# Order of the first batches' work and of the last loads in an attention and expert kernel

## The edit

In the first batches: VectorE does `keys_next(1)` ahead of `soft(0)`, and `keys_next(2)` ahead of `values(1)`. TensorE does `project(2)` between `out_linear(0)` and `route_in(0)`; for that the first rows of batch 0's routing go to bank 4 in place of bank 6 (`ps_k`), and the attention products of batch 1 wait until these rows have been copied out (`ys_ready`). At the end of the batch loop, SyncE issues the last load of expert weights ahead of the stores of the last batch, and the first seven index loads of the second stage ahead of the last residual load.

```diff
--- before.py
+++ after.py
@@ -198,7 +198,7 @@
         HALF = P + EXPERTS
 
         def rows_of(n):
-            return (ps_k if isinstance(n, int) and n == 0 else ps_s, ps_t)
+            return (bank[4] if isinstance(n, int) and n == 0 else ps_s, ps_t)
 
         def rank_of(f):
             return ps_k if isinstance(f, int) and f == BATCH - 1 else ps_t
@@ -298,7 +298,7 @@
                                  source.rearrange("e (k p) f -> (e k) p f", p=P)[bass.ds(b, 1), :, :]
                                  .rearrange("a p f -> p a f")).then_inc(sem("expert_in"), 16)
 
-            def transfers(b, ahead=True, after=True):
+            def transfers(b, ahead=True, after=True, last=False):
                 if ahead:
                     load_demod(b + 3)
                 store_ys(b)
@@ -306,8 +306,9 @@
                     load_xt(b + 3)
                 if after:
                     store_base(b - 1)
-                load_base(b)
-                load_experts(b)
+                if not last:
+                    load_base(b)
+                    load_experts(b)
 
             load_demod(1)
             load_xt(1)
@@ -318,12 +319,15 @@
             sp.wait_ge(sem("weights_lo"), 3 * SPLITS)
             with sp.Fori(1, BATCH - 3) as b:
                 transfers(b)
-            for b in range(BATCH - 3, BATCH):
+            for b in range(BATCH - 3, BATCH - 1):
                 transfers(b, ahead=False)
+            load_experts(BATCH - 1)
+            transfers(BATCH - 1, ahead=False, last=True)
             sp.wait_ge(sem("list_ready"), 2)
             sp.wait_ge(sem("slots_out"), 16 * TILES * BATCH)
             for u in range(LEAD):
                 load_slots(0, u)
+            load_base(BATCH - 1)
             store_base(BATCH - 1)
             for u in range(LEAD, UNROLL):
                 load_slots(0, u)
@@ -482,6 +486,8 @@
                     wait(pe, "probT_ready", n + 1)
                     wait(pe, "val_ready", n + 1)
                     wait(pe, "o_taken", BT * n)
+                    if isinstance(n, int) and n == 1:
+                        wait(pe, "ys_ready", BT)
                     pe.sem_inc(sem("products_passed"), 1)
                 for r in range(8 * half, 8 * half + 8):
                     for q in range(Q):
@@ -516,7 +522,7 @@
 
                 wait(pe, "yT_ready", n + 1)
                 if isinstance(n, int) and n == 0:
-                    wait(pe, "k_taken", 2)
+                    wait(pe, "o_taken", BT)
                 elif not isinstance(n, int) or n + 1 < BATCH:
                     wait(pe, "s_taken", n + 2)
                 for t, rows_ in enumerate(rows_of(n)):
@@ -588,15 +594,11 @@
                     last = nc.tensor.transpose(bank[0][:, k * P:(k + 1) * P], gat[:, 0, k * P:(k + 1) * P], ident)
                 last.then_inc(sem("rx_done"), 1)
 
-            def period(b, after=True, attend_on=True, gram_on=True, project_on=True, next_rank=False, listing=False,
-                       late_project=False):
+            def period(b, after=True, attend_on=True, gram_on=True, project_on=True, next_rank=False, listing=False):
 
                 n, m = b + 1, b + 2
                 shared_in(b, 0)
                 shared_in(b, 1)
-                if late_project:
-                    wait(pe, "ys_ready", BT)
-                    project(2)
                 if after:
                     shared_out(b - 1, 7)
                 if listing:
@@ -650,10 +652,11 @@
             turn(0)
             gram(1, 1)
             out_linear(0)
+            project(2)
             route_in(0)
             pe.wait_ge(sem("weights_hi"), 3 * SPLITS)
             pe.wait_ge(sem("weights_lo"), 3 * SPLITS)
-            period(0, after=False, late_project=True)
+            period(0, after=False)
             with pe.Fori(1, BATCH - 3) as b:
                 period(b)
             period(BATCH - 3, project_on=False)
@@ -1249,8 +1252,8 @@
             keys(0)
             keys_turn(0)
             values(0)
+            keys_next(1)
             soft(0)
-            keys_next(1)
             soft_scale(0)
             soft_turn(0)
             keys(1)
@@ -1258,8 +1261,8 @@
             mod_out(0)
             values_turn(0, 0)
             values_turn(0, 1)
+            keys_next(2)
             values(1)
-            keys_next(2)
             highest(0)
             y_low(0)
             choose(0)
```

## The program it belongs to

```python
def modulated_linear(x, s, aff_w, aff_b, w, b):
    style = s @ aff_w.T + aff_b
    w_mod = w[None] * style[:, None, :]
    w_mod = w_mod * rsqrt(sum(w_mod * w_mod, axis=2) + EPS)[:, :, None]
    return einsum('bni,boi->bno', x, w_mod) + b
kx = modulated_linear(x, s, k_aff_w, k_aff_b, k_w, k_b)      # q = k = v
q = k = v = kx.reshape(B, N, 16, 16)
scores = einsum('bnhd,bnjd->bnhj', q, k) / 4                 # heads against heads of one token
out = einsum('bnhj,bnjd->bnhd', softmax(scores), v).reshape(B, N, F)
h = modulated_linear(out, s, o_aff_w, o_aff_b, o_w, o_b)
logits = h @ router_w.T                                      # 16 experts, the best one is taken
score = sigmoid(max(logits))
e = argmax(logits)
gate, up = split(score * h @ gate_up_proj[e])
routed = (up * silu(gate)) @ down_proj[e]
shared = (silu(h @ shared_gate_w.T) * (h @ shared_up_w.T)) @ shared_down_w.T
return x + shared + routed
```

## Baseline

| | |
|---|---|
| median of 3 runs | 1186.26 us (1184.83 to 1188.8) |
| the profiled execution, its own time | 1178.87 us |
| span of the profiled execution | 1176.9 us |
| PE busy | 1118.3 us (95%) |
| DVE busy | 776.7 us (66%) |
| ACT busy | 637.7 us (54%) |
| POOL busy | 258.9 us (22%) |
| PE busy in 16 to 62 us | 26.38 of 46 us |
| PE busy in 62 to 70 us, granted clock | 5.81 of 8 us, 0.79 |
| PE busy in 70 to 98 us, granted clock | 28.00 of 28 us, 1.00 |
| PE busy in 928 to 945 us, granted clock | 10.78 of 17 us, 0.80 |
| chain that ended last | PE 80%, issue 6%, DMA 6%, POOL 4%, DVE 2%, ACT 1% |

### One profiled run, no edit

The page is one execution under the profiler, slowest core; times in us unless marked ns, Lnnn a source line. Parts: engine busy times, 40 slices in busy tenths (PEclk is TensorE's granted clock), DMA queues, the critical chain, the costliest instruction groups (busy, mean ns, idle before and its releaser), DMA issues.

```text
span 1176.9 us, 49303 instructions
## 1 busy us (share of the span) xinstructions
PE 1118.3 (95%) x19065; PEld 1032.2 (88%) x19066; DVE 776.7 (66%) x1901; ACT 637.7 (54%) x1328; POOL 258.9 (22%) x251
## 2 busy tenths in 40 slices
PE   4589999999999999999999999999999799999996
PEld 3489999999999999999999999999999777888884
DVE  4556666666666666666666666666655488888884
ACT  1445555555555555555555555555555366677663
POOL 0500000000000000000000000000000377777775
PEclk9999999999999999999999999999999899999998
DMA  5012211222221112212223222221111244444441
GB/s 192 21 57 65 62 62 62 75 80 68 80 67 62 62 62 65 65 62 62 62 62 79 81 63 81 65 62 62 62 52 51 76 119 126 141 140 140 144 138 40
DMA packets 81101, 93.60 MB, mean 80 GB/s; under 512 B 21756, under 2 KB 64928, under 8 KB 81060
## 3 DMA queue, kind: packets, MB, share of 16 engines
q1 hardware_dynamic: 68660, 63.63, 18.2%
q0 software_dynamic: 12400, 29.42, 8.2%
HBM read 58.82 MB, written 36.29 MB: 81 GB/s over the span
## 4 chain that ended last, share of the span: by engine, by line
PE 80%; issue 6%; DMA 6%; POOL 4%; DVE 2%; ACT 1%; SPq 0%; POOLq 0%; DVEq 0%; ACTq 0%
PE bank L556 30%; PE bank L567 16%; PE bank L473 7%; PE bank L489 5%; PE bank L459 5%; PE bank L511 5%; PE bank L688 3%; POOL sb_arena L374 3%; PE bank L524 3%; PE bank L701 2%; PE bank L503 2%; DMA out_rows<-sb_res,sb_idx 1%; DMA sb_idx<-slot_table 1%; POOL out_rows L391 1%; DMA routed_rows<-sb_base 1%
## 5 line engine op out<-in xcount | busy, mean ns | idle before, releaser
L556 PE MATMUL bank<-sb_y_hi,sb_gu_hi_w 128*128 128x256 f32 x1024 | 294.0, 287 | 3.2 <-DVE sb_y_lo L1062 2.7
L556 PE MATMUL bank<-sb_y_lo,sb_gu_hi_w 128*128 128x256 f32 x1024 | 287.9, 281 | 0.4 <-issue 0.4
L556 PE MATMUL bank<-sb_y_hi,sb_gu_lo_w 128*128 128x256 f32 x1024 | 286.8, 280 | 0.0
L363 POOL DMA_INDIRECT slot_table<-sb_tokid,sb_slot x64 | 62.3, 974 | 810.8 <-DVE sb_hid L1068 770.6
L811 ACT ACTIVATE sb_hid_hi<-sb_hid 128x256 fp32r<-128x256 f32 x256 | 106.1, 415 | 190.1 <-PE bank L567 138.9
L556 PEld LDWEIGHTS bank<-sb_y_hi,sb_gu_hi_w 128*128 128x128 f32 x1024 | 192.5, 188 | 11.0 <-DVE sb_y_lo L1062 1.7
L556 PEld LDWEIGHTS bank<-sb_y_lo,sb_gu_hi_w 128*128 128x128 f32 x1024 | 192.7, 188 | 0.6 <-issue 0.6
L556 PEld LDWEIGHTS bank<-sb_y_hi,sb_gu_lo_w 128*128 128x128 f32 x1024 | 192.8, 188 | 0.0
L1068 DVE TENSOR_TENSOR sb_hid<-bank,sb_silu 128x256 f32<-128x256 f32 x256 | 107.4, 419 | 124.4 <-ACT sb_silu L805 124.4
L1073 DVE TENSOR_TENSOR sb_hid_lo<-sb_hid,sb_hid_hi 128x256 fp32r<-128x256 f32 x256 | 107.2, 419 | 109.3 <-ACT sb_hid_hi L811 106.0
L567 PE MATMUL bank<-sb_down_hi,sb_hid_hi 128*128 128x256 f32 x512 | 168.5, 329 | 0.2 <-DVE sb_base L1138 0.2
(11 more groups left out here) (140 smaller groups left out, 2086.4 us busy)
## 6 DMA issues: line engine op xcount, KB each, us to landing
sb_arena<-in_xT SPq DMA_DIRECT2D x32, 256.0 KB, 2.8
routed_rows<-sb_ys SPq DMA_DIRECT2D x32, 256.0 KB
y_rows<-sb_ys SPq DMA_DIRECT2D x32, 256.0 KB
sb_base<-in_x SPq DMA_DIRECT2D x32, 256.0 KB, 2.7
sb_e_gu<-in_gate_up SPq DMA_DIRECT2D x32, 256.0 KB, 2.8
routed_rows<-sb_base SPq DMA_DIRECT2D x32, 256.0 KB
sb_e_down<-in_down SPq DMA_DIRECT2D x32, 128.0 KB, 2.9
sb_arena<-demod_rows SPq DMA_DIRECT2D x31, 128.0 KB, 2.9
```

Of the source, the lines that this page charges most:

```text
L363: pool.indirect_dma_start(slot_table[:, :], bass.IndirectOffsetOnAxis(slot[:, t:t + 1], 0), tokid[:, t:t + 1], None, bounds_check=TABLE - ...
L556: last = mm(ps_gu[j % 2][:, h * F:(h + 1) * F], w[:, j // JG, k, lo:lo + P], a[:, k, :], start=(k == 0 and n == 0), stop=(k == KT - 1 and ...
```

## On the chip

Change in run time: -0.54%.

| | before | after |
|---|---|---|
| median | 1182.94 us (15 runs) | 1177.31 us (15 runs) |
| ratio of the undisturbed runs | | 0.9946, 95% interval 0.9921 to 0.997 |
| the profiled execution, its own time | 1178.87 us | 1187.14 us |
| PE busy, 16 to 62 us | 26.38 us | 28.78 us |
| start of the split of batch 0's rows into high and low parts by VectorE (`y_low`) | 57.14 us | 52.83 us |

The change makes the kernel 0.54% faster, 5.6 us by the medians. The ratios leave out the runs of either kernel that took over 1.5% longer than its fastest one; the medians are over all runs. One thing is needed to read the trace: the profiled execution of the changed kernel took 1187.14 us, 10 us over that kernel's median.

What follows compares the result with a forecast made beforehand. TensorE was taken to bound the batch loop, but not the prologue or the passage to the tiles. 5 us from the prologue and 6 from the passage, about 11 us, gave 1186.3 - 11 = 1175.5 us, range 1171 to 1181.5.

Steps and rivals of the forecast that it cites:

- 5 us for the first batches ahead of the loop: Prologue: about 4 us from the second weighing ahead of the maximum, another 1 us net from the third projection ahead of routing.
- 6 us for the passage from the batch loop to the tiles: Passage: index loads 6 us sooner end the ScalarE and TensorE waits, 5.5 us, plus about 0.5 us of clock.
- this step: Prologue, VectorE: second weighing fits into the wait for score products, so batch 0's scaling and chain come about 4 us sooner.
- The third projection ahead of routing: Prologue, TensorE: it no longer stands ahead of batch 1's attention products; 1 us net gain.
- Both terms: Third projection: 2.5 us delay to batch 0's chain, and its 3.53 us removed from ahead of batch 1's attention products.
- The step that failed: Passage: residual and expert loads stood between list (922.90) and index loads (929.04); reordering brings index loads 6 us sooner.
- ScalarE's wait of 4.64 us for the expert weights: Passage: with weights loaded a whole period sooner, this wait goes, along with TensorE's 5.53 us; 5.5 us together.
- The forecast's half microsecond from a higher clock: Passage: with both waits gone the clock should fall less, worth about 0.5 us.
- The way to a slower end: Passage: late residual load holds last sum 6 to 8 us, prologue gives back its gain; about 1190 us, chance of slower 0.04.

## Afterwards

### Why the time fell by 5.6 us and not by 11

The changed kernel took 1177.31 us where 1175.5 was forecast, within the forecast range of 1171 to 1181.5, and faster as forecast. That closeness is in part luck, by the base: the forecast subtracted 11 us from 1186.26, the median of three runs, and the median of fifteen is 1182.94, from which the same sum gives 1171.9. The ratio 0.9946, with an interval of 0.9921 to 0.997, leaves out a gain of 11 us, which is a ratio of 0.991. Of the two halves of the sum, 5 us for the first batches ahead of the loop was about right, and 6 us for the passage from the batch loop to the tiles was not.

**The main cause of the gain is the second weighing of the key weights, done in VectorE's wait for the score products.** With VectorE's new order alone, all else as before, the kernel took 1178.29 us against 1182.19 (ratio 0.9952, interval 0.9923 to 0.998). The split of batch 3's rows into high and low parts, by which the traces are compared, came 4.83 us sooner; with the whole change it came 4.62 us sooner. The gain stays through the batch loop (4.97 us at batch 29), since TensorE is full there. The forecast gave this step about 4 us. Three traces with the new order and three with the old one are 4.85 us apart at batch 3 in the mean, but single pairs of them 3.3 to 6.1 us. A part of that spread is the clock: batch 0's output projection took 1.99 us in two of the three with the new order and 3.29 us in the third (3.22 to 3.78 us in those with the old one). So 4 us has the right size, and a closer agreement would be chance. The step said that the weighing fits into idle time, and it does: 1.01 us within a wait for the score products. That the second weighing and not the third, which moved with it, brings the gain is read from the traces: TensorE had waited 5.55 us for the second, and no trace shows it waiting for the third.

**The weighing also became cheaper, which the forecast did not see.** Its scale-and-multiply pair took 2.86 us in the kernel before, while GpSimd subtracted weights, and 0.88 us at 27.04, before GpSimd began. With the third batch it is the other way round: 0.88 us in the kernel before, at 46.79, after GpSimd had stopped at 46.09, and 1.84 us in the changed kernel, at 44.61, with GpSimd at work until 45.78. Since the second weighing now stands in idle time, its lower cost adds nothing to the gain. The Trainium skill, "SBUF — State Buffer", section "Who interferes with whom", says that a VectorE instruction with two SBUF inputs contends with a GpSimd instruction that reads SBUF. The traces agree, with 0.88 us beside an idle GpSimd and 2.86 us beside a working one.

**The third projection ahead of routing was forecast to gain 1 us net and gained nothing that shows.** The projection alone took 1183.53 us, ratio 0.9992 (interval 0.9962 to 1.0021), with batch 1's rows split 0.36 us later than before. The forecast said that the move would delay batch 0's chain by 2.5 us and take 3.53 us off the way to the attention products of batch 1. Over three traces with the move and three without, the way from batch 0's output projection to the split of its rows is 0.7 us longer in the mean, and the way from there to the split of batch 1's rows 0.9 us shorter. Both terms were too large, and the 1 us left between them is less than two executions differ by. The attention products do start sooner, 60.08 us in the changed kernel against 62.38 with the weighing alone, but most of it is given back behind them. What was missed is the clock behind the wait for the scaled rows: TensorE stands still for 3.3 us, the granted clock falls to its 1.2 GHz level (0.50 over 62 to 66 us in the changed kernel), and whatever comes next pays. Before, that was the projection itself (3.53 us; 1.89 us in its new place, at a granted clock of 1.00). Now it is the attention products (1.93 and 1.60 us, against 1.09 each with the weighing alone) and the gate and up matmuls (0.21 us apart, against 0.12). The wait of 3.3 us was not touched by the change.

**The passage to the tiles was forecast to gain 6 us and gained about 1 us at most.** The step that failed is the sentence that the residual and expert loads stood between the finished list of tiles and the index loads (the loads of the row numbers that each tile gathers), as if nothing else did. SyncE also waits there for the last scatter of token numbers into the slot table, which in the changed kernel is issued at 913.83 and lands 8.47 us later. In the kernel before it was issued at 918.29 and landed 8.5 us later, at 926.8. The store of batch 30's residual rows, for which the residual load waited, landed at 926.61, and with the issue of three loads behind it SyncE was free at 928.07. The two waits thus ended some 1.3 us apart, and taking one away left the other. With the last loads' order alone the kernel took 1181.95 us against 1182.19 (ratio 0.9988, interval 0.9959 to 1.0018). The index loads then follow the split of batch 31's rows by 16.24 us and not 17.23: the 1 us won is the issue of three loads that no longer stands in between. With the last batch's scatters left out of the changed kernel (and with them batch 31's routed rows), it took 1170.48 us, ratio 0.9907, and TensorE's wait for the first gathered rows fell from 5.18 to 0.35 us. The first result of the second stage then came 30.56 us behind the split of batch 31's rows and not 36.71. The 6 us forecast were there, behind another wait.

**ScalarE's wait of 4.64 us for the expert weights went, as forecast, and no gain shows for it,** since TensorE still waited for the gathered rows, 5.18 us against 5.53. The forecast's half microsecond from a higher clock did not come either: the granted clock over the passage stayed at 0.86 with 5 us of waiting in it, and was 1.00 only in the kernel without the scatters.

**The way to a slower end did not come.** The residual load was issued at 930.15, behind 6.80 us of index loads, and landed 3.4 us later, ahead of the last sum at 935.43; the first result was 0.13 us sooner, counted from batch 31's row split, than before.

**The two late landings belong together.** The store of batch 30's residual rows, 256 KB issued right behind the last two scatters, took 7.86 us to land in the kernel before and 7.5 us in the changed one. With the last batch's scatters left out it took 2.2 us. So it was the scatters that made this store late, and with it the residual load. Why the last scatter itself lands so late was not tried. The last eight scatters of the kernel before landed 3.2 to 8.5 us after issue, 5.5 in the median, and the last two are issued only 1.3 us apart. The amount of data in flight does not explain it: in the changed kernel the DMA engines moved nothing from 920 to 922 us (busy share 0.00), and the store landed only at 921.8 and the scatter at 922.30.

### What to carry to other kernels

Before moving work from in front of an issue, list every semaphore that the issuing engine waits for there, with the time at which each is reached, DMA landings included; the chain of waits names only the last of them, and taking that one away is worth no more than the gap to the next. Ask also whether two late landings have one origin: here two small scatters delayed a store by some 5 us. Work that only needs its operands early belongs in a wait that exists anyway, and best ahead of the stretch in which another engine reads the same memory. An item moved away from behind a TensorE wait hands the low clock to the next item; what brought the clock back here was a wait taken away (5.18 us down to 0.35, and 1.00 granted over the passage in place of 0.86).

### What the runs showed of the hardware that was not expected

- A scatter of 128 four-byte numbers to memory landed 8.47 and 8.93 us after its issue at the passage, while an index load of 128 such numbers landed in 2.04 us. The Trainium skill, "DMA: Bandwidth & Descriptors", section "Anatomy of one DMA", gives about 2 us of fixed cost for a transfer issued by GpSimd; the index load (issued by SyncE) is near that, these two scatters took over four times as long, and the measurement decides.
- A 256 KB store issued within half a microsecond behind two such scatters landed 7.3 to 8.0 us after its issue in five kernels, and 2.2 us after it with the scatters left out.
- The same two VectorE instructions took 0.88, 1.84 or 2.86 us by what GpSimd did meanwhile.
- The second stage does not always run at one pace. In the changed kernel's profiled execution the tiles between 20 and 60 came about 3.1 us apart (2.7 in the kernel before), and its waits list gathered rows more often than the kernel before's (19.0 us in 38 waits, against 7.8 us in 10; the columns of the line are us in total, times, longest us):

```profile
PEld bank L679 <- DMA sb_arena<-routed_rows,sb_idx: 19.0, 38, 1.3
```

  The other five profiled executions have the same second stage and kept to 2.7 us between those tiles, among them the one of the whole change without the last scatters, so it belongs to that execution and not to the change. What made it slow stays open.
